# Attention weighted sums in two 64-column tiles, denominators in a bank of their own, one exponential per step

**Profile.** One profiled execution on the slowest core, in us unless ns is written; L12 is line 12 of the kernel. 1 busy time (PEld: TensorE's weight loads), 2 busy tenths in 40 slices (PEclk: granted clock), 3 DMA queues, 4 the chain that ended last, 5 costly groups with the idle time before them and its releaser, 6 DMA issues.

```text
span 2133.6 us, 30227 instructions; the slowest of 8 cores (2126.4 to 2133.6 us)
## 1 busy us (share of the span) xinstructions
PE 2061.0 (97%) x9752; PEld 862.9 (40%) x9752; DVE 813.1 (38%) x1338; ACT 786.9 (37%) x1278; POOL 506.6 (24%) x656
## 2 busy tenths in 40 slices
PE   4899999999999999999999999999999999999999
PEld 3443322223223333334444444444444444444444
DVE  5633466667795444342452222222222222222222
ACT  3436999989897767750100100000000100100100
POOL 0000216535322524534111111111111111111111
PEclk9999999999999999999999999999999999999999
DMA  8624212123222212224444444455444444444445
GB/s 221 175 55 109 45 26 41 21 40 76 35 60 99 74 66 80 80 80 149 147 148 157 150 152 154 151 185 200 156 148 158 149 155 151 152 155 150 156 148 197
DMA packets 73556, 258.67 MB, mean 121 GB/s; under 512 B 8512, under 2 KB 8768, under 8 KB 71360
## 3 DMA queue, kind: packets, MB, share of 16 engines
q0 software_dynamic: 61344, 222.98, 34.5%
q1 hardware_dynamic: 12064, 33.76, 4.6%
HBM read 169.29 MB, written 8.39 MB: 83 GB/s over the span
## 4 chain that ended last, share of the span: by engine, by line
PE 87%; DVE 4%; ACT 4%; issue 3%; DMA 1%; ACTq 0%; DVEq 0%; SPq 0%; POOLq 0%
PE pf L383 67%; PE pav L412 9%; PE ps L401 6%; ACT et L786 3%; PE ps L329 3%; PE ps L319 1%; DMA ring<-x 1%; PE ps L309 1%; DVE rm L550 1%; DMA q<-wvt 1%; DVE bst L480 0%; PE pav L298 0%; DVE qm L546 0%; DVE den L605 0%; ACT sigma L790 0%
## 5 line engine op out<-in xcount | busy, mean ns | idle before, releaser
L383 PE MATMUL pf<-q,ring 128*128 128x512 bf16 x4096 | 896.2, 379 | 1.7 <-DVE tm L557 0.9
L786 ACT ACTIVATE et<-ps,bias_s 128x512 bf16<-128x512 f32 x1024 | 620.4, 715 | 112.6 <-PE ps L403 110.3
L383 PEld LDWEIGHTS pf<-q,ring 128*128 128x128 bf16 x4096 | 399.5, 98 | 488.5 <-issue 9.5
L746 ACT ACTIVATE th<-pf,sg_s 128x512 f32<-128x512 f32 x128 | 88.1, 688 | 1038.0 <-PE pf L383 1037.8
L822 POOL DMA_DIRECT2D ring<-wf x384 | 204.6, 533 | 1068.7 <-PE pf L383 1051.0
L383 PE MATMUL pf<-fused,ring 128*128 128x512 bf16 x2048 | 447.3, 379 | 0.3 <-DVE tm L557 0.3
L383 PEld LDWEIGHTS pf<-fused,ring 128*128 128x128 bf16 x2048 | 200.0, 98 | 242.9 <-issue 2.4
L412 PE MATMUL pav<-et,v_tm 128*128 128x512 bf16 x1024 | 284.3, 381 | 0.8 <-ACT et L786 0.7
L572 DVE SCALAR_TENSOR_TENSOR sqb<-th,pf 128x512 bf16<-128x512 f32 x128 | 88.0, 688 | 431.2 <-ACT th L746 431.1
L401 PE MATMUL ps<-q,k_fm 64*128 64x512 bf16 x512 | 184.3, 383 | 22.4 <-ACT et L786 21.1
L579 DVE SCALAR_TENSOR_TENSOR fused<-pf,su_s,sqb 128x512 bf16<-128x512 f32 x128 | 96.1, 751 | 274.5 <-PE pf L383 274.1
(11 more groups left out here) (107 smaller groups left out, 1109.4 us busy)
## 6 DMA issues: line engine op xcount, KB each, us to landing
ring<-wf POOLq DMA_DIRECT2D x384, 512.0 KB, 3.5
ring<-wqt POOLq DMA_DIRECT2D x32, 512.0 KB, 5.4
ring<-x SPq DMA_DIRECT2D x11, 1024.0 KB, 9.5
q<-x SPq DMA_DIRECT2D x5, 1024.0 KB, 6.8
x1a<-xt SPq DMA_DIRECT2D x1, 4096.0 KB, 18.6
x1b<-xt SPq DMA_DIRECT2D x2, 2048.0 KB, 10.2
yt<-x1a SPq DMA_DIRECT2D x16, 256.0 KB, 4.4
yt<-x1b SPq DMA_DIRECT2D x16, 256.0 KB, 4.3
```

Source lines behind the costliest of these rows:

```text
L383: ins = t.matmul(bank, w, rhs, start=(c == 0), stop=(c == n - 1))
L746: a.activation(th[:], fbank[BANK[key]][:], AF.Tanh, scale=sg_s[:, 16 * qt + it:16 * qt + it + 1]).then_inc(S["th"], 1)
L786: a.activation(et[:, (2 * n + s) % 10, :], sbank[2 * (n % 2) + s][:], AF.Exp, bias=bias_s[:, 2 * P + s:2 * P + s + 1], scale=0.125).then_i ...
```

**Timings so far.**

| | before |
|---|---|
| time, median of 3 | 2134.18 us |
| runs | 2133.72, 2134.18, 2134.23 us |
| profiled execution: span of its slowest core (core 3) | 2133.6 us |
| spans of the 8 cores | 2126.4 to 2133.6 us |
| TensorE (PE) busy, whole span | 2061.0 us (97%) |
| VectorE (DVE), ScalarE (ACT) busy | 813.1 us (38%), 786.9 us (37%) |
| GpSimd (POOL) busy | 506.6 us (24%) |
| chain of waits, by engine | PE 87%, DVE 4%, ACT 4%, issue 3%, DMA 1% |
| granted TensorE clock, mean per core | 0.993 to 0.998 |

**Task.**

```python
x = x + attn(layernorm(x)); x = x + ffn(layernorm(x))          # 4 x 2048 x 2048

def attn(x):
    q = x @ Wq.T; k = x @ Wk.T; v = x @ Wv.T                    # q: 2048 wide, k and v: 512
    probs = softmax(einsum('bsqhd,bthd->bqhst', qh, kh) / 8)    # 4 queries x 8 heads, width 64
    a_dot = einsum('bqhst,bthd->bsqhd', probs, vh)
    sigma_q = elu(q)                                            # four groups of 512
    a_mem = sigma_q @ memory / (sigma_q @ memory_norm)
    w = sigmoid(memory_weight)
    return a_dot * (1 - w) + a_mem * w

def ffn(x):                                                     # 2048 -> 8192 -> 2048
    fuse = silu(x @ w_gate * s_gate) * (x @ w_up * s_up)
    return (fuse @ w_down) * s_down
```

**Change tried.**

- The two heads' weighted sums go to one bank as two 64-column tiles, `tile_position=(0, 0)` and `(0, 64)`, with 64 columns of v as weights each.
- The denominators go to a second bank with a weight of ones, also as two 64-column tiles. How many such matmuls there are depends on the pair's `LEVEL`: at 0 two per step; at 1 VectorE first adds the exponentials of two steps, and there are two per two steps; at 2 (from pair 21 on) it adds those of four, and there are two per four steps. Pairs 1, 2, 3, 4, 7, 10, 13 and 16 have level 1, the other 13 before pair 21 have level 0.
- A step's scores of both heads lie in one tile of two banks, and one exponential of 1024 columns takes both. Its bias is the lower of the two heads'.
- All pairs go through their steps in twos (a "cycle"): two steps of scores, weighted sums and denominators of the cycle before, then the parts.
- The weighted sums leave in one copy and the denominators in another (they were two copies and two more that moved the denominators across partitions); GpSimd multiplies them in one operation of 128 partitions instead of two of 64.

```diff
+LEVEL = {P: 2 if P >= F_FROM else 1 if P in (1, 2, 3, 4, 7, 10, 13, 16) else 0 for P in range(32)}
...
+def attend_at(C):
+
+    return [divmod(n, 16) for n in (2 * C - 2, 2 * C - 1) if 0 <= n < 512]
...
+def denominators_at(C):
+
+    out = []
+    if 0 <= C - 2 < 256 and LEVEL[(C - 2) // 8] == 1:
+        out.append(C - 2)
+    if 0 <= C - 2 < 256 and (C - 2) in FOLDI:
+        out.append(C - 2)
+    return out
...
-        avb = [pst("pav0"), pst("pav1")]
+        avb = pst("pav")
+        denb = pst("pden")
...
             def attend(P, kt):
+
                 n = 16 * P + kt
+                t.wait_ge(S["ex"], n + 1)
+                if kt == 0 and P > 0:
+                    t.wait_ge(S["avfree"], P)
                 for s in range(2):
-                    t.wait_ge(S["ex"], 2 * n + s + 1)
-                    if kt == 0 and P > 0:
-                        t.wait_ge(S["avfree"], 2 * P - 1 + s)
-                    t.matmul(avb[s][:], v_tm[:, kt, P % 4, 64 * s:64 * s + 128], et[:, (2 * n + s) % 10, :],
-                             start=(kt == 0), stop=(kt == 15)).then_inc(S["av"], 1)
+                    ins = t.matmul(avb[64 * s:64 * s + 64, :],
+                                   v_tm[:, kt, 128 * (P % 4) + 64 * s:128 * (P % 4) + 64 * s + 64],
+                                   et[:, (2 * n + s) % 10, :], start=(kt == 0), stop=(kt == 15),
+                                   tile_position=(0, 64 * s))
+                if LEVEL[P] > 0:
+                    ins.then_inc(S["av"], 1)
+
+            def sum_step(P, kt):
+
+                n = 16 * P + kt
+                if kt == 0 and P > 0:
+                    t.wait_ge(S["denfree"], P)
+                for s in range(2):
+                    ins = t.matmul(denb[64 * s:64 * s + 64, :], onesb[:], et[:, (2 * n + s) % 10, :],
+                                   start=(kt == 0), stop=(kt == 15), tile_position=(0, 64 * s))
+                ins.then_inc(S["av"], 1)
+
+            def sum_cycle(C):
+
+                P, j = divmod(C, 8)
+                if LEVEL[P] == 1:
+                    t.wait_ge(S["add"], ADDI[C] + 1)
+                    buf, first = esum[:, C % 4, :], j == 0
+                else:
+                    t.wait_ge(S["fold"], FOLDI[C] + 1)
+                    buf, first = esum[:, (C - 1) % 4, :], j == 1
+                if first and P > 0:
+                    t.wait_ge(S["denfree"], P)
+                for s in range(2):
+                    ins = t.matmul(denb[64 * s:64 * s + 64, :], onesb[:], buf[:, 512 * s:512 * s + 512],
+                                   start=first, stop=(j == 7), tile_position=(0, 64 * s))
+                ins.then_inc(S["dsum"], 1)
+
+            def weigh(C):
+                for Cd in denominators_at(C):
+                    sum_cycle(Cd)
+                for Pa, kt in attend_at(C):
+                    attend(Pa, kt)
+                    if LEVEL[Pa] == 0:
+                        sum_step(Pa, kt)
...
             for P in range(32):
-                for k in range(16):
-                    if P < F_FROM:
-                        scores(P, k)
-                        for key, c in FILL[P][k]:
-                            part(key, c)
-                        for Pa, kt in AV_AT.get(16 * P + k, ()):
-                            attend(Pa, kt)
...
+                for j in range(8):
+                    scores(P, 2 * j)
+                    scores(P, 2 * j + 1)
+                    weigh(8 * P + j)
+                    for key, c in FILL[P][2 * j] + FILL[P][2 * j + 1]:
+                        part(key, c)
...
+            def add_steps(C):
...
+                v.wait_ge(S["ex"], 2 * C + 2)
+                v.tensor_tensor(esum[:, C % 4, :], et_of(2 * C), et_of(2 * C + 1), ALU.add).then_inc(S["add"], 1)
+                if C in FOLDI:
+                    v.wait_ge(S["add"], ADDI[C] + 1)
+                    v.tensor_tensor(esum[:, (C - 1) % 4, :], esum[:, (C - 1) % 4, :], esum[:, C % 4, :],
+                                    ALU.add).then_inc(S["fold"], 1)
...
-                    for s in range(2):
-                        if n >= 5:
-                            a.wait_ge(S["av"], 2 * (n - 5) + s + 1)
-                        a.activation(et[:, (2 * n + s) % 10, :], sbank[2 * (n % 2) + s][:], AF.Exp,
-                                     bias=bias_s[:, 2 * P + s:2 * P + s + 1], scale=0.125).then_inc(S["ex"], 1)
+                    if n >= 5:
+                        a.wait_ge(S["av"], n - 4)
+                        if (n - 5) // 2 in ADDI:
+                            a.wait_ge(S["add"], ADDI[(n - 5) // 2] + 1)
+                    a.activation(et_of(n), spair[n % 2][:], AF.Exp, bias=bias_w[:, P:P + 1],
+                                 scale=0.125).then_inc(S["ex"], 1)
```

More of the change, by code:

```diff
@@ L28 @@
     "bn", "sqrt", "apply", "tr", "trev", "kv", "kvfree", "ksq", "qsq", "vinit", "wcol", "csu",
-    "fdone", "ffree", "bias", "sc", "ex", "av", "avfree", "num", "rcp", "pt", "padd", "stat",
+    "fdone", "ffree", "bias", "sc", "ex", "av", "avfree", "add", "fold", "dsum", "denfree", "rcp", "pt", "padd", "stat",
     "emin", "eexp", "sigma", "tm", "var2", "sqrt2", "lns", "ln2", "ln2b", "th", "fuse", "y", "dve", "pool", "accz",
@@ L152 @@
 DONE = [[g for g, c in FILL[P][k] if c == group_size(g) - 1] for P in range(32) for k in range(16)]
[L155 to L162, removed]
+def attend_at(C):
+    return [divmod(n, 16) for n in (2 * C - 2, 2 * C - 1) if 0 <= n < 512]
+ADDS = [C for C in range(256) if LEVEL[C // 8] >= 1]
+ADDI = {C: i for i, C in enumerate(ADDS)}
+FOLDS = [C for C in range(1, 256, 2) if LEVEL[C // 8] == 2]
+FOLDI = {C: i for i, C in enumerate(FOLDS)}
+def denominators_at(C):
[5 more added lines that the diff above has]
+    return out
+DSUMI = {C: i for i, C in enumerate(C for at in range(258) for C in denominators_at(at))}
 K_AFTER = {9: 0, 11: 1, 13: 2}
@@ L230, in build_nc @@
         bias_s = sbt("bias_s", [128, 64], F32)
+        bias_w = sbt("bias_w", [128, 32], F32)
         kmq = sbt("kmq", [128, 16], F32)
@@ L237, in build_nc @@
         k_fm = sbt("k_fm", [128, 4, 2048], BF16)
-        v_tm = sbt("v_tm", [128, 16, 4, 192], BF16)
+        v_tm = sbt("v_tm", [128, 16, 512], BF16)
+        onesb = sbt("onesb_s", [128, 64], BF16)
+        esum = sbt("esum", [128, 4, 1024], BF16)
         q0 = sbt("q0", [128, 16, 512], BF16)
@@ L253, in build_nc @@
         acc = sbt("acc", [128, 2, 512], F32)
-        sbank = [pst("ps%d" % i) for i in range(4)]
-        avb = [pst("pav0"), pst("pav1")]
+        spair = [es.enter_context(nc.psum_tensor("ps%d" % i, [128, 1024], F32)) for i in range(2)]
+        sbank = [spair[i // 2][:, 512 * (i % 2):512 * (i % 2) + 512] for i in range(4)]
+        avb = pst("pav")
+        denb = pst("pden")
         fbank = [pst("pf0"), pst("pf1")]
-        tbank = [avb[h][:].bitcast(BF16) for h in range(2)]
+        tbank = [avb[:].bitcast(BF16), denb[:].bitcast(BF16)]
         S = {k: es.enter_context(nc.semaphore("s_" + k)) for k in SEM_NAMES}
@@ L276, in build_nc, with et_of @@
         ga = sqb[:, 0, :]
-        avs_f = [fused[:, 12 + 2 * s:14 + 2 * s, :].rearrange("p a t -> p (a t)").bitcast(F32) for s in range(2)]
-        avs_q = [q1[:, 2 * s:2 + 2 * s, :].rearrange("p a t -> p (a t)").bitcast(F32) for s in range(2)]
+        avs_f = fused[:, 12:14, :].rearrange("p a t -> p (a t)").bitcast(F32)
+        avs_q = q1[:, 0:2, :].rearrange("p a t -> p (a t)").bitcast(F32)
         def avs_of(P):
             return avs_f if P < F_FROM else avs_q
+        def et_of(n):
+            return et[:, (2 * n) % 10:(2 * n) % 10 + 2, :].rearrange("p h t -> p (h t)")
         sig32 = sigma[:].rearrange("p a t -> p (a t)").bitcast(F32)
@@ L287, in build_nc @@
         rstd = sig32[:, 512:1024]
-        v_ev = v_tm[:].rearrange("p i a (c d) -> p i a c d", d=64)
         def run_pe(t):
@@ L318, in project_v @@
                 for c in range(16):
-                    ins = t.matmul(sbank[gi % 4][:], lnq[i // 4][:, c, (i % 4) * 128:(i % 4 + 1) * 128],
+                    ins = t.matmul(sbank[gi % 4], lnq[i // 4][:, c, (i % 4) * 128:(i % 4 + 1) * 128],
                                    wv[:, :, c, :], start=(c == 0), stop=(c == 15))
@@ L328, in project_k @@
                 for c in range(16):
-                    ins = t.matmul(sbank[gi % 4][:], wk[:, kc, c * 128:(c + 1) * 128], lnq[qt][:, c, :],
+                    ins = t.matmul(sbank[gi % 4], wk[:, kc, c * 128:(c + 1) * 128], lnq[qt][:, c, :],
                                    start=(c == 0), stop=(c == 15))
@@ L338, in project_q @@
                 for c in range(16):
-                    ins = t.matmul(sbank[gi % 4][:], ringw[slot_of(unit)][:, c, :], lnq[0][:, c, :],
+                    ins = t.matmul(sbank[gi % 4], ringw[slot_of(unit)][:, c, :], lnq[0][:, c, :],
                                    start=(c == 0), stop=(c == 15))
@@ L399, in scores @@
                 if n >= 2:
-                    t.wait_ge(S["ex"], 2 * (n - 1))
```

(87 more changed lines are left out.)

**Effect.** The edit cost 1.8% of the run time.

The changed kernel takes 2172.0 us against 2134.0: its runs took 2170.6, 2172.0 and 2172.7 us, and the ratio to the kernel before is 1.0178, 95% interval 1.0164 to 1.0191. The forecast was 2094 us, with 2070 to 2130 as range. Executions in which the cores of one die showed a lower granted clock than the others and took longer are left out of all comparisons here.

What follows compares the result with a forecast made beforehand. TensorE and ScalarE were taken to limit the head pairs' first 410 us by turns, with TensorE far busier in the next 320; savings of 20, 10 and 20 us less some 10 gave about 40, so 2094 us, range 2070 to 2130.

Steps and rivals of the forecast that it cites:

- Column tiles run side by side: Head pairs, TensorE: two column tiles cost one matmul's 0.22 us, as two row tiles do; a tiling switch about 0.1.
- The rival, tiles one after the other and 2230 us: Head pairs: each tile pair costs another 0.22 us, denominators add 136 us on TensorE, about 2230 us; slower given 0.14.
- 20 us from the pairs that carry FFN work: 11 pairs with FFN: a two-step cycle's weighted sums, denominators and switches fall from 1.1 to 0.85 us, saving 20 us.
- 30 us from the pairs before, and more from a lighter ScalarE: Before FFN: level 0 saves 10 us, level 1 20; one exponential at about 1.05 us for 1.21 returns 2.5 per pair.
- VectorE's additions find room, since it is busy 281 of 410 and 145 of 320 us: Head pairs' two windows: VectorE has room for adding exponentials, though additions stand before evacuations in its queue.
- 10 us off for waits: Head pairs: some 10 us deducted for additions ahead of evacuations and waits at pair borders, where one bank serves both heads.

**Why the forecast was wrong.**

The forecast was 2094 us, 40 below the kernel before; measured were 2172, 38 above. The main cause is the adding of exponentials on VectorE. With the additions taken out and two denominator matmuls at every step instead, the kernel took 2138.7 us (ratio to before 1.0019). With as few matmuls as in the change but without additions, so that part of the denominators was left out, it took 2107.8 us (0.9876). With the same additions put back, into buffers that TensorE does not read, it took 2147.7 (1.0063). So the additions cost 40 us where TensorE itself never waits for them, and 24 more where it reads the sums and a late copy holds it up, for matmuls that are worth 31. The loss of 38 us is their sum with what the rest of the change gained: 26 less, 40 more, 24 more.

- **Column tiles run side by side: right.** The forecast took it that two matmuls in 64-column tiles cost one matmul's 0.22 us and each switch of tiling about 0.1 more; the trace shows 0.22 and 0.09. The rival, tiles one after the other and 2230 us, did not happen; the time ended on its side for another reason.
- **20 us from the pairs that carry FFN work: right in mechanism.** The saving was to come from fewer denominator matmuls. From the first exponential of pair 21 to the last weighted sum these pairs took 320.9 us before and 295.0 with fewer matmuls and no additions, 26 less. In the changed kernel they took 326.1.
- **30 us from the pairs before, and more from a lighter ScalarE: mis-sized.** These 21 pairs took 452.3 us before, and 449.7 with fewer matmuls and no additions (on all cores 449.9 to 453.0, and 444.6 to 451.1). The eight pairs with level 1 gained 0.9 to 1.4 us each instead of 2.4; level 0 gained next to nothing, and pair 17 lost 1.4 to 4.5 us, by core. An exponential of 1024 columns did cost what was forecast (1.06 us), and TensorE's busy time fell by 19 us in spite of a lower clock. But its idle time rose from 21 to 37 us, in waits for exponentials and for VectorE (some 7 us more of each). Whether the steps in twos bring these waits, no run shows.
- **"VectorE's additions find room, since it is busy 281 of 410 and 145 of 320 us": the step that failed.** The forecast let the additions go on beside TensorE's work at no cost but a part of some 10 us. A mean share says nothing of when a result is there. The additions sit in one queue with evacuations, norms, biases and copies, and three things hang on that queue. TensorE waits for sums (26 us). A pair of level 0 behind one of level 1 needs the denominators' bank again at once, and its copy stood behind a norm and a bias: 4.5 us of idling in each of three pairs and 2.0 in another; with the copy moved ahead of the norm, and nothing else, the kernel took 2156.5 us, 15.5 less. And the exponentials wait for the additions before they overwrite what is being added: with TensorE's reading of the sums put off by a cycle as well, its wait for sums fell from 27 to 1.4 us, the exponentials' wait for additions rose from 17 to 26, TensorE's wait for exponentials from 29 to 43, and the time was the same (2158.1).
- **The additions had no price of their own in the sum, and they cost more than their undisturbed time.** In the trace the 124 that lie beside GpSimd's work for less than half of their length took 0.62 to 0.69 us, the 72 others 1.42 in the mean and up to 2.92. With GpSimd's sums for the second normalization cut to one column the kernel took 2144.2 us, 28 less. The Trainium skill has a rule for this in "SBUF — State Buffer", Who interferes with whom: a VectorE instruction with two SBUF inputs contends with a GpSimd instruction that reads SBUF. The trace agrees: an addition that lay across two operations of GpSimd took 2.73 us and ended only 0.6 us after the second. The operations of GpSimd were there before, and without additions they cost TensorE nothing that the trace shows (in pair 26 it was busy for all of 26.8 us); the change made VectorE's work of this kind part of the loop.
- **10 us off for waits: far too little.** From 180 to 1000 us TensorE was idle for 31 us before and for 89 after, 58 more; and a mean granted clock of 0.97 for 1.00 is by estimate at most 25 us of 820, less where TensorE was idle at the lower clock anyway. The clock was not in the sum at all. It fell behind idle times, the longest ones among them: after the 4.5 us in pair 8 four matmuls took 1.89 us instead of 1.04. Without additions, and with more column-tile work, it was 0.99. That the idle times bring the low clock is read from this order of events; no run changes the one without the other.

**What to carry to other kernels.**

Work moved to an engine that is half idle is free only if its results are due later than the worst delay of that engine's queue; read the queue at the points where a result is needed, not the busy share. Work out every consumer of the moved work, the reuse of its input buffers too: putting off one consumer only makes the next one wait. And where TensorE saves matmuls in exchange for waits, the waits can cost twice, as they did here: once as idle time (58 us more) and once in the clock behind them (by estimate up to 25).

**What the runs showed of the hardware.**

- VectorE's additions of two bf16 tiles of 1024 columns took 0.69 us, and 1.42 in the mean where GpSimd worked for half of their time or more; even operations on single columns were caught (a product of two 128x1 operands 1.25 us in one place, 0.16 in the mean with GpSimd's sums cut).
- An idle time of TensorE of 2 to 5 us was followed in several places by a stretch at 1.2 GHz: after 2.61 us of waiting in pair 26, eight matmuls took 3.44 us instead of 1.90. It was not so everywhere: after 2.04 us in pair 4 and 1.82 us in pairs 6, 9 and 12 the granted clock stayed at 1.00.
- Two 64-column tiles with different moving data ran in the time of one matmul of 128 columns, 0.22 us from start to start.
